# Gate matmuls per token from half the partitions into two shared banks, with VectorE's order and one GpSimd wait changed

## Chip, cores and metric

One Trainium2 chip, eight cores in two dies (cores 0 to 3 and 4 to 7). The same program runs on all eight, each with its own 1024 of 8192 tokens. The time is that of the slowest core on the device, in microseconds.

## What is computed

The reference adds two blocks to the input. The first is attention in a window of five tokens. The second chooses experts by product keys: a query per token, eight heads, the eight best of 64 keys on each of two sides, then the eight best of the 64 pairs. So each token has 64 chosen experts out of 4096, each with a gate.

```python
sc, pk = jax.lax.top_k(all_scores, K)
indices = jnp.take_along_axis(all_idx, pk, axis=-1)
wd = down[indices]
hmid = jnp.einsum('bnd,bnhkd->bnhk', inputs, wd)
hmid = jax.nn.sigmoid(sc) * jax.nn.gelu(hmid, approximate=False)
wu = up[indices]
return jnp.einsum('bnhk,bnhkd->bnd', hmid, wu)
```

## The kernel before

The kernel doesn't gather rows. It multiplies every token with all 4096 columns of down, applies Gelu, multiplies with a dense grid of gates that is zero where an expert isn't chosen, and multiplies with all of up.

Stages: attention over 34 windows of tokens comes first. Then, from 249.5 us on, four groups of 256 tokens go through the expert stage, in rounds of 16 steps, with a software pipeline over the groups. In round r, `experts` runs on every engine for s_ = 0 to 15: choices for group r+2 (`choice_scores` on TensorE, L769; `choices` on VectorE, one of eight parts per step, so 128 tokens in eight steps), first products and Gelu of group r+2 (`hidden`, L817 and L970), gates of group r+1, and second products of group r (`add_up`, L799). Round -1 has no `add_up`, round 2 has neither choices nor `hidden`, round 3 only `add_up`.

The gates of a unit q of 16 tokens are made so. The 64 codes of a token (row 0 to 127, column 0 to 31 of the 4096 experts) are turned with a transpose, so that partition p holds a chosen expert. 128 partitions hold two tokens, one in partitions 0 to 63 and one in 64 to 127 (`side`). VectorE writes one-hots of the row (`rows_hot`) and of the column (`cols_hot`, both L1343), and multiplies the column one-hots with the gates (`cols_gate`, L1354); a gate is kept as a 16-bit part and a 16-bit remainder (PARTS = 2). `gates(q)` on TensorE (L829) multiplies rows by gated columns, which sums over the 64 chosen experts. Since both tokens of a partition pair go through one matmul, gate_parts has a zero block for the other token: 2 x 2 slots, of which half are zero. `weigh(q)` on VectorE (L1374) multiplies the unit's block of grid with the sums in PSUM.

GpSimd computes the fp32r remainder of the weighed grid for `add_up` (`split_weights`, L608), after ScalarE rounded it (L993).

The order on each engine is the order of the code; there are waits on semaphores between engines. Those that matter here:

`one_hots(q)` waits for `gates(q - 2)`, whose tiles it overwrites; `gates(q)` for the one-hots and gated parts of q and, since two banks are used in turn, for `weigh(q - 2)`; `weigh(q)` for `gates(q)`; `add_up` for GpSimd's split of its step.

In step s_ of round r VectorE handles the product of unit 16(r+1) + s_ - 1 and the one-hots and gated parts of unit 16(r+1) + s_ + 1, and TensorE the gates of unit 16(r+1) + s_. Where rows below speak of a round, its stretch runs from the first product (L1374) of a group to that of the next; round -1 begins with unit 0.

## Time and profile before

| | us |
|---|---|
| median of 3 runs | 571.23 (570.26 to 571.94) |
| profiled execution, time | 568.8 |
| its span, slowest core (core 0) | 567.0 |
| spans of the eight cores | 556.7 to 567.0 |
| VectorE busy in the span of core 0 | 499.2 (88%) |
| TensorE (matmul) busy | 482.6 (85%) |
| ScalarE busy | 294.3 (52%) |
| GpSimd busy | 244.1 (43%) |

The busy time of a pipelined engine is the time in which at least one of its instructions is under way. VectorE's busy time holds also the time in which an instruction has begun and can't proceed. A timeline row gives an instruction's start and length; the next one on the same engine may start a little before its end, so that the distance of starts is what an instruction costs in a stream. TensorE's clock is given as granted, a share of 2.4 GHz.

### The profile page before, as it was taken

How to read it: one execution, taken by the hardware profiler on the slowest of the kernel's cores; microseconds unless marked ns; L12 is line 12 of the kernel's file. 1: busy time of each engine (PE TensorE's matmuls, PEld its weight loads, DVE VectorE, ACT ScalarE, POOL GpSimd, SP SyncE). 2: the span in 40 equal slices, each digit the busy share in tenths (PEclk: the TensorE clock that was granted, in tenths of full speed). 3: DMA queues.
4: the chain of work that ended last, by engine and by line, in shares of the span. 5: the costliest groups of instructions: out<-in, count | busy, mean ns of one | idle time of the engine just before them, and what ended most of it. 6: DMA issues, size and time to landing. Idle time of an engine off the chain costs nothing.

```text
span 567.0 us, 12679 instructions; the slowest of 8 cores (556.7 to 567.0 us)
## 1 busy us (share of the span) xinstructions
PE 482.6 (85%) x4216; PEld 441.4 (78%) x4216; DVE 499.2 (88%) x1978; ACT 294.3 (52%) x728; POOL 244.1 (43%) x204
## 2 busy tenths in 40 slices
PE   4699799999999999797766879899698897776797
PEld 3699699898999898685565767779687697776697
DVE  2689799999988999849999999999999999999843
ACT  2389789999988887236622333423423243122232
POOL 3206588787866776208600003413433243363300
PEclk9599989999999999799899979999999999899999
DMA  6023665547432320046442242425343353233263
GB/s 175 30 73 110 211 177 177 185 134 234 140 119 74 124 95 1 20 129 217 160 153 86 76 116 90 167 76 168 113 131 113 113 150 93 75 93 94 94 173 107
DMA packets 46673, 69.01 MB, mean 122 GB/s; under 512 B 5264, under 2 KB 21648, under 8 KB 46608
## 3 DMA queue, kind: packets, MB, share of 16 engines
q1 hardware_dynamic: 46064, 67.67, 38.9%
q8 instruction: 34, 0.56, 0.4%
q10 hardware_dynamic: 544, 0.52, 0.3%
q14 instruction: 31, 0.25, 0.1%
HBM read 56.64 MB, written 11.53 MB: 120 GB/s over the span
## 4 chain that ended last, share of the span: by engine, by line
DVE 59%; PE 24%; issue 7%; DMA 3%; SPq 2%; ACT 2%; DVEq 1%; POOL 0%; ACTq 0%
DVE cols_gate L1354 9%; DVE rows_hot L1343 8%; PE bank L799 5%; DVE topi L1276 4%; PE bank L817 4%; DVE cols_hot L1343 4%; PE bank L706 3%; DVE flat L1128 3%; DVE grid L1374 3%; PE bank L691 3%; DVE top L1270 2%; DVE bst L1143 2%; DVE flat L1172 2%; DVE flat L1192 2%; PE bank L721 2%
## 5 line engine op out<-in xcount | busy, mean ns | idle before, releaser
L608 POOL TENSOR_TENSOR wgt_lo<-grid,wgt_hi 128x512 fp32r<-128x512 f32 x48 | 68.9, 1438 | 139.8 <-ACT wgt_hi L993 139.8
L993 ACT ACTIVATE wgt_hi<-grid 128x512 fp32r<-128x512 f32 x64 | 40.4, 631 | 84.9 <-PE bank L799 81.5
L799 PE MATMUL bank<-up_hi,wgt_hi 128*128 128x256 f32 x256 | 78.3, 306 | 6.8 <-POOL wgt_lo L608 3.7
L817 PE MATMUL bank<-ln_hi,down_hi 128*128 128x256 f32 x256 | 79.1, 309 | 3.8 <-DMA down_lo<-down_lo_scratch 2.2
L829 PE MATMUL bank<-cols_gate,rows_hot 128*128 128x64 f16 x1024 | 42.6, 195 | 39.2 <-DVE cols_gate L1354 28.1
L817 PE MATMUL bank<-ln_lo,down_hi 128*128 128x256 f32 x256 | 74.6, 291 | 0.0
L817 PE MATMUL bank<-ln_hi,down_lo 128*128 128x256 f32 x256 | 74.4, 291 | 0.0
L829 PEld LDWEIGHTS bank<-cols_gate,rows_hot 128*128 128x128 f16 x1024 | 36.0, 99 | 48.1 <-issue 47.0
L799 PE MATMUL bank<-up_hi,wgt_lo 128*128 128x256 f32 x256 | 72.6, 284 | 0.0
L970 ACT ACTIVATE grid<-bank 128x512 f32<-128x512 f32 x64 | 38.1, 597 | 66.1 <-PE bank L817 64.8
L799 PE MATMUL bank<-up_lo,wgt_hi 128*128 128x256 f32 x256 | 72.4, 283 | 0.0
L691 PE MATMUL bank<-ln_hi,wgt_lo 128*128 128x256 f32 x272 | 59.7, 304 | 7.7 <-ACT flat L879 3.9
L1354 DVE TENSOR_TENSOR cols_gate<-cols_hot,gate_parts 128x1024 f16<-128x1024 f16 x64 | 58.0, 906 | 0.1
L579 POOL TENSOR_TENSOR room<-room,flat 128x512 f32<-128x512 f32 x31 | 39.7, 1282 | 41.5 <-DVE flat L1172 41.5
L706 PE MATMUL bank<-wgt_hi,ln_hi 128*128 128x258 f32 x272 | 55.4, 301 | 0.9 <-DVE flat L1232 0.9
L817 PEld LDWEIGHTS bank<-ln_hi,down_hi 128*128 128x128 f32 x256 | 51.4, 201 | 6.1 <-DMA down_lo<-down_lo_scratch 3.3
L799 PEld LDWEIGHTS bank<-up_hi,wgt_hi 128*128 128x128 f32 x256 | 48.9, 191 | 8.9 <-POOL wgt_lo L608 3.9
L1343 DVE TENSOR_TENSOR rows_hot<-iota_rows,codesT 128x1024 f16<-128x1024 f16 x64 | 55.7, 870 | 0.2 <-PE bank L829 0.2
L691 PEld LDWEIGHTS bank<-ln_hi,wgt_lo 128*128 128x128 f32 x272 | 45.1, 193 | 12.5 <-DVE ln_lo L1184 12.0
L817 PEld LDWEIGHTS bank<-ln_lo,down_hi 128*128 128x128 f32 x256 | 51.4, 201 | 1.2 <-issue 1.2
L817 PEld LDWEIGHTS bank<-ln_hi,down_lo 128*128 128x128 f32 x256 | 51.2, 200 | 0.0
L799 PEld LDWEIGHTS bank<-up_lo,wgt_hi 128*128 128x128 f32 x256 | 48.9, 191 | 0.2 <-issue 0.2
(150 smaller groups left out, 1380.0 us busy)
## 6 DMA issues: line engine op xcount, KB each, us to landing
down_lo<-down_lo_scratch SPq DMA_DIRECT2D x64, 256.0 KB, 3.0
up_lo<-up_lo_scratch SPq DMA_DIRECT2D x64, 256.0 KB, 2.7
flat<-x_tiles SPq DMA_DIRECT2D x34, 256.0 KB, 2.7
grid<-down_t SPq DMA_DIRECT2D x16, 256.0 KB, 4.5
down_lo_scratch<-down_lo SPq DMA_DIRECT2D x16, 256.0 KB, 3.5
grid<-up_c SPq DMA_DIRECT2D x16, 256.0 KB, 4.0
up_lo_scratch<-up_lo SPq DMA_DIRECT2D x16, 256.0 KB, 2.5
flat<-w_query SPq DMA_DIRECT2D x4, 512.0 KB, 4.3
```

Of the source, the lines that this page charges most:

```text
L579: g.tensor_tensor(acc_mid[:, 0, :], acc_mid[:, 0, :], l2, ALU.add).then_inc(stats_added, 1)
L608: g.tensor_tensor(wgt_lo[s_ % 2][:, :, :].rearrange(tokens, b=ST), grid[d // ST % 2][:, :, s_, :, :].rearrange("p b c t -> p c b t"), wgt_ ...
L691: last = mm(ps_g[:, m, :], w, x_, start=(t_ == 0), stop=(t_ == len(terms) - 1))
L706: last = mm(ps_v[b], x_, w, start=(t_ == 0), stop=(t_ == len(terms) - 1))
L799: last = mm(ps_y[:, u, :], w, t_, start=(s_ == 0 and m == 0), stop=(s_ == ST - 1 and m == len(terms) - 1))
L817: last = mm(ps_hid[s_ % 2][:, c * GT:(c + 1) * GT], w, x_, start=(m == 0), stop=(m == len(terms) - 1))
L829: last = mm(ps_gate[s_ % 2][:, j * 2 * HK:(j + 1) * 2 * HK], rows_hot[s_ % 2][:, j // 2, :, j % 2], cols_gate[s_ % 2][:, 2 * m:2 * m + 2, ...
L970: a(grid[d // ST % 2][:, :, d % ST, :, :].rearrange("p b c t -> p c b t"), ps_hid[d % 2][:, :].rearrange("p (c b t) -> p c b t", c=CS, b=S ...
L993: a(wgt_hi[s_ % 2][:, :, :].rearrange(tokens, b=ST), grid[r % 2][:, :, s_, :, :].rearrange("p b c t -> p c b t"), ACT.Copy).then_inc(wgt_r ...
L1276: v.max_index(topi[:, p * NH + h, :], top[:, p * NH + h, :], ps_sim[p][:, h * NK:(h + 1) * NK]).then_inc(topi_ready, 1)
L1343: last = v.tensor_tensor(hits[s_ % 2][:, :, :, :], iota[:, :, :].unsqueeze(1).broadcast_to(shape), codesT[u][:, a_, j:j + PS].rearrange("p ...
L1354: v.tensor_tensor(cols_gate[s_ % 2][:, :, :, :, :], cols_hot[s_ % 2][:, :, :, :].unsqueeze(1).broadcast_to(shape), gate_parts[u][:, s_ % T ...
```

## The change

Gates are computed per token. Each matmul takes the 64 partitions of one token (`side`) and writes 32 columns: even tokens into one bank, odd ones into a second. `gateT`, `gate_parts` and `cols_gate` lose the zero block. Both banks are used by every unit, and `gates(q)` waits for `weigh(q - 1)`. VectorE's step is in the order product, one-hots, gated parts, choices. GpSimd's `split_weights` waits for the gated parts of its step. The memsets of `gateT` and `gate_parts` go.

```diff
@@ -142,12 +142,12 @@
-        gateT = [sb(f"gateT{i}", [P, TS, 2, PS]) for i in range(2)]
-        gate_parts = [sb(f"gate_parts{i}", [P, TS, PARTS * 2, PS], f16) for i in range(2)]
+        gateT = [sb(f"gateT{i}", [P, TS, PS]) for i in range(2)]
+        gate_parts = [sb(f"gate_parts{i}", [P, TS, PARTS, PS], f16) for i in range(2)]
-        cols_gate = [sb(f"cols_gate{i}", [P, PARTS * 2, PS // 2, HK, 2], f16) for i in range(2)]
+        cols_gate = [sb(f"cols_gate{i}", [P, PARTS, PS // 2, HK, 2], f16) for i in range(2)]
@@ -210,7 +210,9 @@
-        bank = [ctx.enter_context(nc.psum_tensor(f"bank{i}", [P, 512], f32)) for i in range(8)]
+        bank = [ctx.enter_context(nc.psum_tensor(f"bank{i}", [P, 512], f32)) for i in range(5)]
+        both = ctx.enter_context(nc.psum_tensor("both", [P, 2, 512], f32))
+        bank += [both[:, 0, :], both[:, 1, :], ctx.enter_context(nc.psum_tensor("bank7", [P, 512], f32))]
@@ -229,7 +231,7 @@
-        ps_gate = [bank[5], bank[6]]
+        ps_gate = both[:, :, 0:PS * HK].rearrange("p h (j n) -> p h j n", j=PS)
@@ -542,9 +544,6 @@
-            for u in range(2):
-                g.memset(gateT[u][:, :, :, :], 0.0)
-                g.memset(gate_parts[u][:, :, :, :], 0.0)
@@ -604,6 +603,7 @@
                 wait(pool, y_done, d - 1)
+                wait(pool, first_ready, min(d + ST + 2, ST * GROUPS))
@@ -613,7 +613,7 @@
-                g.tensor_tensor(gate_parts[u][:, :, 2:4, :], gateT[u][:, :, :, :], gate_parts[u][:, :, 0:2, :],
+                g.tensor_tensor(gate_parts[u][:, :, 1, :], gateT[u][:, :, :], gate_parts[u][:, :, 0, :],
@@ -823,11 +823,12 @@
                 wait(pe, first_ready, q + 1)
-                wait(pe, gated, q - 1)
-                for j in range(PS):
+                wait(pe, gated, q)
+                for t in range(2 * PS):
+                    j, side = t // 2, slice(t % 2 * (P // 2), (t % 2 + 1) * (P // 2))
-                        last = mm(ps_gate[s_ % 2][:, j * 2 * HK:(j + 1) * 2 * HK], rows_hot[s_ % 2][:, j // 2, :, j % 2],
-                                  cols_gate[s_ % 2][:, 2 * m:2 * m + 2, j // 2, :, j % 2], start=(m == 0), stop=(m == PARTS - 1))
+                        last = mm(ps_gate[:, t % 2, j, :], rows_hot[s_ % 2][side, j // 2, :, j % 2],
+                                  cols_gate[s_ % 2][side, m, j // 2, :, j % 2], start=(m == 0), stop=(m == PARTS - 1))
                 last.then_inc(gate_done, 1)
             def experts(half, par):
@@ -1036,8 +1037,8 @@
-                    a(gateT[u][side, :, h, :], gates_, ACT.Identity, bias=0.5 * GATE, scale=0.5 * GATE)
-                    last = a(gate_parts[u][side, :, h, :], gates_, ACT.Identity, bias=0.5 * GATE, scale=0.5 * GATE)
+                    a(gateT[u][side, :, :], gates_, ACT.Identity, bias=0.5 * GATE, scale=0.5 * GATE)
+                    last = a(gate_parts[u][side, :, 0, :], gates_, ACT.Identity, bias=0.5 * GATE, scale=0.5 * GATE)
@@ -1350,7 +1351,7 @@
-                shape = [P, PARTS * 2, PS // 2, HK, 2]
+                shape = [P, PARTS, PS // 2, HK, 2]
@@ -1370,8 +1371,8 @@
-                block_ = grid[g % 2][:, b, :, :, :].rearrange("p s c t -> p (s c) t")
-                v.tensor_tensor(block_, block_, ps_gate[b % 2][:, :].rearrange("p (t n) -> p n t", n=HK),
+                block_ = grid[g % 2][:, b, :, :, :].rearrange("p s c (j h) -> p (s c) j h", h=2)
+                v.tensor_tensor(block_, block_, ps_gate[:, :, :, :].rearrange("p h j n -> p n j h"),
             def experts(half, par):
@@ -1381,15 +1382,14 @@
-                    if is_group(g):
-                        one_hots(ST * g + b, 2 * g + b // TS, b)
+                    if is_group(g):
+                        one_hots(ST * g + b, 2 * g + b // TS, b)
+                        first_parts(ST * g + b, 2 * g + b // TS, b)
-                    if is_group(g):
-                        first_parts(ST * g + b, 2 * g + b // TS, b)
```

VectorE in round 1, step 2 and the start of step 3, before (grid<-grid,bank is `weigh`, top<-bank the choice `best_keys`):

```order
L1343 TENSOR_TENSOR rows_hot<-iota_rows,codesT 128x1024 [waits gate_done]
L1343 TENSOR_TENSOR cols_hot<-iota_cols,codesT 128x256
L1374 TENSOR_TENSOR grid<-grid,bank 128x512 [waits gate_done]
L1354 TENSOR_TENSOR cols_gate<-cols_hot,gate_parts 128x1024 [waits hits_ready]
L1270 MAX top<-bank 128x8 [waits sim_done]
L1270 MAX top<-bank 128x8 x7
L1270 MAX top<-bank 128x8 [waits sim_done]
L1270 MAX top<-bank 128x8 x2
L1343 TENSOR_TENSOR rows_hot<-iota_rows,codesT 128x1024 [waits gate_done]
L1343 TENSOR_TENSOR cols_hot<-iota_cols,codesT 128x256
L1374 TENSOR_TENSOR grid<-grid,bank 128x512 [waits gate_done]
```

and with the change:

```order
L1375 TENSOR_TENSOR grid<-grid,both 128x512 [waits gate_done]
L1344 TENSOR_TENSOR rows_hot<-iota_rows,codesT 128x1024 [waits gate_done]
L1344 TENSOR_TENSOR cols_hot<-iota_cols,codesT 128x256
L1355 TENSOR_TENSOR cols_gate<-cols_hot,gate_parts 128x512 [waits hits_ready]
L1271 MAX top<-bank 128x8 [waits sim_done]
L1271 MAX top<-bank 128x8 x7
L1271 MAX top<-bank 128x8 [waits sim_done]
L1271 MAX top<-bank 128x8 x2
L1375 TENSOR_TENSOR grid<-grid,both 128x512 [waits gate_done]
L1344 TENSOR_TENSOR rows_hot<-iota_rows,codesT 128x1024 [waits gate_done]
L1344 TENSOR_TENSOR cols_hot<-iota_cols,codesT 128x256
```

The product stands ahead of the one-hots instead of behind them, cols_gate has half its elements, and the choices come right behind it.

TensorE, the last matmuls of `hidden`, `gates` and the first of `add_up` in round 0, before:

```order
L817 MATMUL bank<-ln_lo,down_hi 128x256
L817 MATMUL bank<-ln_hi,down_lo 128x256
L829 MATMUL bank<-cols_gate,rows_hot 128x64 [waits gated,first_ready,hits_ready]
L829 MATMUL bank<-cols_gate,rows_hot 128x64 x15
L799 MATMUL bank<-up_hi,wgt_hi 128x256 [waits up_in3,wgt_split]
L799 MATMUL bank<-up_lo,wgt_hi 128x256
L799 MATMUL bank<-up_hi,wgt_lo 128x256
```

and with the change:

```order
L817 MATMUL bank<-ln_lo,down_hi 128x256
L817 MATMUL bank<-ln_hi,down_lo 128x256
L830 MATMUL both<-cols_gate,rows_hot 128x32 [waits gated,first_ready,hits_ready]
L830 MATMUL both<-cols_gate,rows_hot 128x32 x31
L799 MATMUL bank<-up_hi,wgt_hi 128x256 [waits up_in3,wgt_split]
L799 MATMUL bank<-up_lo,wgt_hi 128x256
L799 MATMUL bank<-up_hi,wgt_lo 128x256
```

One `gates` has 32 matmuls of 32 columns in the place of 16 of 64.

GpSimd, the end of round -1 and rounds 0 to 2, before:

```order
L616 TENSOR_TENSOR gate_parts<-gateT,gate_parts 128x8x16 [waits ct_read]
L616 TENSOR_TENSOR gate_parts<-gateT,gate_parts 128x8x16 [waits ct_read,first_ready]
L608 TENSOR_TENSOR wgt_lo<-grid,wgt_hi 128x512 [waits wgt_rounded] x2
L608 TENSOR_TENSOR wgt_lo<-grid,wgt_hi 128x512 [waits y_done,wgt_rounded] x3
L616 TENSOR_TENSOR gate_parts<-gateT,gate_parts 128x8x16 [waits ct_read,first_ready]
L608 TENSOR_TENSOR wgt_lo<-grid,wgt_hi 128x512 [waits y_done,wgt_rounded] x8
L616 TENSOR_TENSOR gate_parts<-gateT,gate_parts 128x8x16 [waits ct_read,first_ready]
```

and with the change:

```order
L616 TENSOR_TENSOR gate_parts<-gateT,gate_parts 128x8x8 [waits ct_read]
L616 TENSOR_TENSOR gate_parts<-gateT,gate_parts 128x8x8 [waits ct_read,first_ready]
L608 TENSOR_TENSOR wgt_lo<-grid,wgt_hi 128x512 [waits first_ready,wgt_rounded] x2
L608 TENSOR_TENSOR wgt_lo<-grid,wgt_hi 128x512 [waits first_ready,y_done,wgt_rounded] x3
L616 TENSOR_TENSOR gate_parts<-gateT,gate_parts 128x8x8 [waits ct_read,first_ready]
L608 TENSOR_TENSOR wgt_lo<-grid,wgt_hi 128x512 [waits first_ready,y_done,wgt_rounded] x8
L616 TENSOR_TENSOR gate_parts<-gateT,gate_parts 128x8x8 [waits ct_read,first_ready]
```

No instruction moves; each wgt_lo also waits for first_ready, and gate_parts has half its elements.

## Rows read from the trace of the kernel before

**Rows 1.** Span and mean granted clock of cores 0 and 2.
```profile
core 0: 567.0 us, clock 0.964
...
core 2: 557.3 us, clock 0.926
```
**Rows 2.** VectorE groups: count, busy us, mean ns, idle before.
```profile
L1354 DVE TENSOR_TENSOR cols_gate<-cols_hot,gate_parts 128x1024 f16<-128x1024 f16 x64 | 58.0, 906 | 0.1
L1343 DVE TENSOR_TENSOR rows_hot<-iota_rows,codesT 128x1024 f16<-128x1024 f16 x64 | 55.7, 870 | 0.2 <-PE bank L829 0.2
```
**Rows 3.** Core 0, rounds -1 to 2: us, busy PE, PEld, DVE, ACT, POOL, clock.
```profile
288.50:348.80 60.30, 45.20 (x481) 38.89 (x480) 58.44 (x232) 17.25 (x40) 4.41 (x4) 0.94 0.34 101
348.80:419.20 70.40, 60.96 (x631) 55.41 (x630) 68.56 (x234) 24.62 (x52) 22.57 (x18) 1.00 0.37 117
419.20:491.40 72.20, 60.80 (x673) 57.10 (x672) 70.53 (x232) 24.23 (x50) 24.77 (x19) 1.00 0.39 119
491.40:534.60 43.20, 31.71 (x390) 29.11 (x389) 42.61 (x62) 9.81 (x20) 21.06 (x15) 0.92 0.33 99
```
**Rows 4.** Core 2, the same columns, rounds -1 to 1.
```profile
284.90:345.10 60.20, 48.54 (x470) 41.47 (x470) 58.34 (x232) 17.00 (x39) 3.99 (x4) 0.78 0.30 96
345.10:415.50 70.40, 69.33 (x642) 63.68 (x641) 65.88 (x233) 25.10 (x52) 21.84 (x18) 0.81 0.38 122
415.50:480.60 65.10, 62.61 (x674) 59.81 (x673) 63.32 (x233) 24.24 (x50) 26.43 (x19) 0.93 0.38 127
```
**Rows 5.** Timeline, VectorE, round -1: start us, us, instruction.
```profile
299.05 0.67 DVE L1343 TENSOR_TENSOR rows_hot<-iota_rows,codesT 128x1024 f16<-128x1024 f16 x1
299.64 0.28 DVE L1343 TENSOR_TENSOR cols_hot<-iota_cols,codesT 128x256 f16<-128x256 f16 x1
299.84 0.68 DVE L1374 TENSOR_TENSOR grid<-grid,bank 128x512 f32<-128x512 f32 x1
300.44 0.68 DVE L1354 TENSOR_TENSOR cols_gate<-cols_hot,gate_parts 128x1024 f16<-128x1024 f16 x1
301.04 0.35 DVE L1270 MAX8 top<-bank 128x8 f32<-128x64 f32 x2
```
**Rows 6.** Timeline, VectorE and GpSimd, round 1.
```profile
434.76 1.62 DVE L1354 TENSOR_TENSOR cols_gate<-cols_hot,gate_parts 128x1024 f16<-128x1024 f16 x1
434.57 1.27 POOL L608 TENSOR_TENSOR wgt_lo<-grid,wgt_hi 128x512 fp32r<-128x512 f32 x1 [2.70 <-ACT wgt_hi L993]
```
**Rows 7.** Timeline, VectorE, round 2.
```profile
508.91 0.68 DVE L1343 TENSOR_TENSOR rows_hot<-iota_rows,codesT 128x1024 f16<-128x1024 f16 x1
509.51 1.37 DVE L1343 TENSOR_TENSOR cols_hot<-iota_cols,codesT 128x256 f16<-128x256 f16 x1
...
512.00 1.79 DVE L1343 TENSOR_TENSOR rows_hot<-iota_rows,codesT 128x1024 f16<-128x1024 f16 x1
```
**Rows 8.** Timeline, TensorE, round 0: last product, gates, next products.
```profile
383.26 0.28 PE L817 MATMUL bank<-ln_hi,down_lo 128*128 128x256 f32 x1
383.38 0.66 PE L829 MATMUL bank<-cols_gate,rows_hot 128*128 128x64 f16 x16
383.87 0.36 PE L799 MATMUL bank<-up_hi,wgt_hi 128*128 128x256 f32 x1
...
386.80 0.38 PE L829 MATMUL bank<-cols_gate,rows_hot 128*128 128x64 f16 x7
```
**Rows 9.** Timeline, TensorE, round 1, gates around choice scores.
```profile
446.11 0.64 PE L829 MATMUL bank<-cols_gate,rows_hot 128*128 128x64 f16 x16 [1.24 <-issue]
...
452.95 0.23 PE L829 MATMUL bank<-cols_gate,rows_hot 128*128 128x64 f16 x2
```
**Rows 10.** Core 0, round 2, one gates() group, columns as in rows 3.
```profile
492.78:493.60 0.82, 0.82 (x16) 0.82 (x17) 0.71 (x2) 0.00 (x0) 0.75 (x1) 0.50 0.75 182
```
**Rows 11.** Timeline, TensorE of core 2, round 0, granted clock 0.81.
```profile
364.66 0.69 PE L829 MATMUL bank<-cols_gate,rows_hot 128*128 128x64 f16 x16 [1.07 <-issue]
...
368.48 0.71 PE L829 MATMUL bank<-cols_gate,rows_hot 128*128 128x64 f16 x16
```

## Prediction

> **What bounds the kernel now.** I read the cores first, then VectorE's groups, then the busy time round by round, then single units in the timeline. A unit is one gates() with the work around it; a round has 16 of them.
>
> The cores end at different times and clocks: core 0 after 567.0 us at a mean granted clock of 0.964, core 2 after 557.3 us at 0.926 [rows 1]. The slower clock has the shorter span, so TensorE's rate does not set the end today. VectorE's idle time before its two costliest groups is 0.1 and 0.2 us over 64 instructions each [rows 2]. Core 0's rounds -1, 0, 1 and 2 take 60.3, 70.4, 72.2 and 43.2 us, with VectorE busy 58.4, 68.6, 70.5 and 42.6 of them. TensorE is busy 61.0 of 70.4 in round 0 [rows 3]. VectorE bounds core 0, and TensorE stands less than 10 us a round behind.
>
> Part of VectorE's busy time is waiting. In round -1, where GpSimd has nearly nothing to do, its unit starts at 0.59, 0.20, 0.60 and 0.60 us distance: rows, columns, product, gated parts [rows 5]. In round 1 a gated part started at 434.76 lasts 1.62 us, until GpSimd's split of 434.57 to 435.84 is over [rows 6]. Over all 64 units rows_hot means 870 ns and cols_gate 906 ns, against 0.67 and 0.68 us undisturbed [rows 2, 5]. Rounds 0 and 1 have the same VectorE work as round -1 and 10.1 and 12.1 us more of its time [rows 3]: that is the price of these collisions.
>
> Core 2 is another case. At granted clock 0.81 its round 0 has TensorE busy 69.3 of 70.4 us; round 1, at 0.93, takes 65.1 us [rows 4]. Two bounds thus lie close together, and which one decides differs by core.
>
> **The change, part by part.** (1) cols_gate shrinks from 1024 to 512 elements. By the distances, 1024 elements of 16 bits cost 0.60 us and 256 cost 0.20 us [rows 5], so 0.133 us per 256 and 0.067 fixed: 512 cost 0.33 us. That is 0.27 us a unit, 4.3 us of VectorE a round.
>
> (2) GpSimd's split waits for first_parts of the same iteration. Behind that come the choices (maximum and index searches) and the product, which I saw at the same length whether GpSimd was running or not; the split, some 1.3 us [rows 6], lies beside them. Collisions stay where the choice is itself an elementwise operation between two tiles (pair, pick_keys, encode) or shorter than the split: I estimate 2.5 us per eight units, 5 a round, against 10 to 12 today. Behind the waiting split stand the other splits and the gate remainders; add_up waits for it. The split starts when iteration s has its gated parts, and add_up needs it an iteration later, behind VectorE's product and gates: hidden while a unit lasts over 1.3 + 1.4 us. Without that cover it would cost up to 1.3 us a unit.
>
> (3) The product now comes first, and one pair of banks serves every unit, so gates(q) waits for product q-1 rather than q-2. TensorE can run less far ahead. Gates and product in turn need about 0.6 + 0.8 + 0.2 us, below either engine's unit, so the loop does not bind; where choice_scores (3.4 us: 6.84 from gates to gates against 3.42 without them [rows 8, 9]) stand between gates, VectorE waits a little more: 1 us a round.
>
> (4) Sixteen matmuls of 64 columns become 32 of 32 columns from half the partitions. This decides. Today the sixteen occupy 383.38 to 383.87, 0.49 us or 31 ns each [rows 8]; in a stretch at granted clock 0.50 they take 0.82 us or 51 ns each [rows 10]. Sixty-four columns are 26.7 ns at 2.4 GHz and 53.3 at 1.2, so the pace follows columns, with about 4 ns beside them at full clock. If that holds at 32 columns, a group takes 32 x (13.3 + 4) = 0.56 us. If the pace of a matmul stays 31 ns it takes 0.99. No row shows 32 columns or half the partitions. I take the middle, 0.78: 0.29 us more a unit. The Trainium skill, page TensorE: Matmul & The Clock Gate, section "Wait — 56ns, not 53.3ns?", says that starts of matmuls never come closer than about 25 ns; by it a group takes an estimated 0.80 us. The 31 ns of the rows don't contradict it.
>
> (5) The remainder (128x8x8 instead of 128x8x16), the missing memsets: GpSimd is busy 4 to 25 us of each round [rows 3], cost and gain nothing; were that cover gone, under 1 us. The product reads two banks in turn; today it reads with a stride and costs 0.60 us [rows 5]. I take no change; the other end is twice that.
>
> **The sum.** A TensorE-bound unit of 3.42 us (gates at 383.38, next at 386.80 [rows 8]) becomes 3.71. Round 0 or 1 then needs 16 x 3.71 + 2 x 3.42 for choice scores + 1.1 for turned codes and group input (my estimate) = 67.3 us on TensorE, and on VectorE 58.4 - 4.3 + 5 + 1 = 60. So the bound passes to TensorE.
>
> Core 0: round -1, free of GpSimd, -4. Round 0 70.4 to 67.5, -3; round 1 72.2 to 67.5, -4.5. Round 2 has units of 3.1 us (rows_hot at 508.91 and 512.00, with 0.7 to 1.1 us of waiting in each [rows 7]); new: 1.73 of work, and the split, started behind the gated parts, covers 0.6 by the product and blocks rows_hot for 0.9 more, 2.7. Nine units gain 0.4 and a few early ones of 2 us lose 0.7: -1.5. Core 0: 567.0 - 13 = 554.
>
> Core 2: round -1 (60.2 us at granted clock 0.78 [rows 4]) -3.5, round 2 -2. Round 0 at 0.81 is TensorE's: unit 3.82 us (364.66 to 368.48 [rows 11]), plus 0.29, 16 times: +4.8. Round 1, half of it at 0.81: +4.5. Sum +3.8: 557.3 + 3.8 = 561. So the slowest core becomes one of the 0.92 group, provided that it is granted the same clock, and the chip gains 567.0 - 561.1 = 5.9 us. The profiled execution took 568.8 us, 1.8 over its span; the median of the runs is 571.2, 2.4 above that. Forecast: 571.2 - 5.9 = 565.3, say **565 us**.
>
> **Rivals.**
> A. The half-partition matmuls overlap, or go by columns: 0.56 us a group, +0.07 a unit. Core 2: -3.5 + 1.1 + 1 - 2 = 554; core 0 about 547. Time 554 + 4.2 = 558. For it: the pace at two clocks. Against: at 32 columns the fixed part may be larger than 4 ns.
> B. Each matmul keeps 31 ns: 0.99 us a group, +0.5 a unit: core 2 -3.5 + 8.4 + 8 - 2 = 568; 572 us, no change.
> C. TensorE empties its pipe when it goes from full to half partitions and back. A product is 0.28 us long and its successor starts 0.12 later [rows 8], so an empty pipe costs 0.16, twice a unit: +0.32 on 0.78, and 5 us in each of rounds 0 and 1 more than forecast: 575, slower. The decisive point is a group of about 0.97 us, where core 2 reaches 567. With a wait at each of the 16 changes of side as well, the group would pass 1.5 us and the time 588. For it: nothing in the trace mixes the two. The Trainium skill, TensorEngine Tiling (Array Packing), section "Key Properties", states that changing the tiling mode drains TensorE; no run here shows it yet.
> D. The product with two banks costs 1.2 us instead of 0.6: 9.6 us a round on VectorE; core 0 then -4 + 9.6 in round -1, about 70 us in rounds 0 and 1, +8 in round 2: 578. Against it: the stride of today is free.
> E. The wait moves the collisions but does not remove them (pick and encode hit each time): TensorE is the bound anyway, so 566.
>
> **Chances.** Forecast with E 0.37, A 0.24, B 0.15, C 0.17 (0.05 of it near 588), D 0.07. A measurement of this kernel tells about 0.3%, 1.7 us, from no change. Faster: 0.58 (A and 0.34 of the forecast, whose slow end is within 0.3%); same: 0.15 (that end and most of B); slower: 0.27 (C, D and the rest of B). The range for eight in ten reaches from A to C and D: 554 to 582 us. The forecast's own range, for groups of 0.7 to 0.9 us, is 562 to 569.
>
> **What would show it.** cols_gate at 0.4 us long and mean rows_hot near 0.75 confirm (1) and (2). From a gates row to the next product: 0.78 us confirms (4), 0.56 is A, 0.99 B; a gap before the first or behind the last matmul is C. L1375 at 0.68 confirms (5). Round 0 of core 0 near 67.5 us with TensorE busy nearly all of it, and round 0 of core 2 near 75, confirm the passing of the bound. I am wrong if the group's length is off by 0.2 us, since each 0.1 us is 3 us of the time, or if the low cores are granted another clock when TensorE has more to do.

## The result and the profile after

The changed kernel takes 550.07 us (547.80 to 551.22, 4 runs) against 570.75 us (569.64 to 571.94, 4 runs) of the kernel before on the same chip: ratio 0.9631, 95% interval 0.9599 to 0.9663, so 21 us faster. The forecast of 565 had the direction, but not the size, and 550 lies below its range. A second measurement on another chip gave 549.23 us, ratio 0.9647 (0.9625 to 0.9668). Times here and below are medians of all executions, while ratios leave out those in which the chip was in its slower state.

The cores of the profiled execution (549.96 us), to be read beside [rows 1]: none is granted a mean clock near 0.92.

```profile
core 0: 543.9 us, clock 0.975
...
core 2: 545.2 us, clock 0.962
...
core 4: 548.2 us, clock 0.956
```

The rounds -1 to 2 of core 0, from first product to first product, with the columns of [rows 3]:

```profile
284.20:342.30 58.10, 43.04 (x720) 36.06 (x721) 54.71 (x232) 15.92 (x38) 2.22 (x3) 0.94 0.35 101
342.30:408.10 65.80, 65.08 (x924) 58.49 (x924) 59.98 (x232) 25.75 (x54) 22.78 (x18) 1.00 0.44 132
408.10:470.70 62.60, 61.00 (x910) 56.26 (x909) 59.02 (x232) 24.77 (x51) 22.30 (x18) 1.00 0.46 134
470.70:511.10 40.40, 33.31 (x651) 29.64 (x651) 38.67 (x65) 9.83 (x20) 19.07 (x15) 0.96 0.39 106
```

Beside [rows 3] they are 2.2, 4.6, 9.6 and 2.8 us shorter. TensorE is busy 65.1 of 65.8 us in round 0 and 61.0 of 62.6 in round 1, while VectorE's busy time there fell from 68.6 and 70.5 to 60.0 and 59.0: in these two rounds the bound has passed to TensorE. Rounds -1 and 2 stay nearer to VectorE's, busy 54.7 of 58.1 and 38.7 of 40.4 us.

The two elementwise operations that stood in the way, over rounds 0 and 1 alone (32 units), before and then after; columns as in [rows 2]:

```profile
L1354 DVE TENSOR_TENSOR cols_gate<-cols_hot,gate_parts 128x1024 f16<-128x1024 f16 x32 | 34.3, 1073 | 0.0
L1343 DVE TENSOR_TENSOR rows_hot<-iota_rows,codesT 128x1024 f16<-128x1024 f16 x32 | 24.0, 749 | 0.2 <-PE bank L829 0.2
```

```profile
L1344 DVE TENSOR_TENSOR rows_hot<-iota_rows,codesT 128x1024 f16<-128x1024 f16 x32 | 22.0, 688 | 0.0
L1355 DVE TENSOR_TENSOR cols_gate<-cols_hot,gate_parts 128x512 f16<-128x512 f16 x32 | 13.6, 425 | 1.8 <-DVE cols_hot L1344 0.5
```

The gated part fell from 1073 to 425 ns: 0.25 us of it is its smaller size (0.68 against 0.43 undisturbed), 0.4 us are collisions with GpSimd that have gone. The 0.69 and 0.42 of single instructions are now also the means, so these two hardly meet the split in rounds 0 and 1. Part of the collisions moved instead of going: in the same two rounds `room` of 128x256 means 1273 ns instead of 292 (4 of them), `room` of 128x1024 1578 instead of 1135 (4), `pos` 592 instead of 191 (8), 9 us together. The Trainium skill, SBUF — State Buffer, section "Who interferes with whom", states that a VectorE instruction with two SBUF inputs contends with a GpSimd instruction that reads SBUF; the trace agrees: cols_gate is lengthened to 1.62 us over a split [rows 6], the product, with one input in PSUM, never is (at most 686 ns in the 64 before, 689 in the 64 after).

A unit of VectorE in round -1 on core 0, to be read beside [rows 5]:

```profile
295.14 0.67 DVE L1375 TENSOR_TENSOR grid<-grid,both 128x512 f32<-128x512 f32 x1
295.73 0.68 DVE L1344 TENSOR_TENSOR rows_hot<-iota_rows,codesT 128x1024 f16<-128x1024 f16 x1
296.33 0.28 DVE L1344 TENSOR_TENSOR cols_hot<-iota_cols,codesT 128x256 f16<-128x256 f16 x1
296.65 0.43 DVE L1355 TENSOR_TENSOR cols_gate<-cols_hot,gate_parts 128x512 f16<-128x512 f16 x1
296.99 0.49 DVE L1271 MAX8 top<-bank 128x8 f32<-128x64 f32 x3
```

cols_gate costs 0.34 us instead of 0.60, but starts 0.32 behind cols_hot instead of 0.20: it waits for a semaphore that the instruction just ahead of it sets. Before, the product stood between the two.

TensorE's gates in round 0 of core 4, to be read beside [rows 8]:

```profile
366.51 0.57 PE L830 MATMUL both<-cols_gate,rows_hot 64*128 64x32 f16 x32
...
369.84 0.28 PE L817 MATMUL bank<-ln_hi,down_lo 128*128 128x256 f32 x1
370.06 0.57 PE L830 MATMUL both<-cols_gate,rows_hot 64*128 64x32 f16 x32
370.55 0.39 PE L799 MATMUL bank<-up_hi,wgt_hi 128*128 128x256 f32 x1
370.78 0.29 PE L799 MATMUL bank<-up_lo,wgt_hi 128*128 128x256 f32 x1
```

From the first gate matmul to the next product it is 0.49 us, as before, though there are 32 matmuls: 15.3 ns each. The group starts 0.22 behind the last product (0.12 before), and the second product comes 0.23 behind the first (0.20 before). So a unit of 3.42 us became 3.55 (366.51 to 370.06), not 3.71.

### The profile page after: what moved, and what is told of

Read it like the earlier page. It is cut to its first block, busy times and chain, and to the rows that moved or that the text cites. A ratio compares the mean times of both kernels' runs of the same rounds, so it can differ in the third digit from the quotient of the medians.

```text
span 548.2 us, 14725 instructions; the slowest of 8 cores (541.6 to 548.2 us)
## 1 busy us (share of the span) xinstructions
PE 488.0 (89%) x5240; PEld 441.4 (81%) x5240; DVE 469.3 (86%) x1978; ACT 295.0 (54%) x728; POOL 237.5 (43%) x200
## 4 chain that ended last, share of the span: by engine, by line
PE 45%; DVE 40%; issue 5%; ACT 3%; DMA 3%; POOL 1%; SPq 1%; DVEq 1%; POOLq 0%; ACTq 0%
PE bank L799 15%; PE bank L817 10%; PE bank L769 4%; DVE rows_hot L1344 4%; PE both L830 3%; DVE grid L1375 3%; DVE flat L1129 3%; PE bank L706 3%; DVE bst L1144 3%; PE bank L691 2%; DVE flat L1173 2%; DVE topi L1277 2%; DVE flat L1193 2%; DVE ln_lo L1185 2%; DVE bst L1137 2%
## 5 line engine op out<-in xcount | busy, mean ns | idle before, releaser
L608 POOL TENSOR_TENSOR wgt_lo<-grid,wgt_hi 128x512 fp32r<-128x512 f32 x48 | 64.5, 1345 | 126.7 <-DVE cols_gate L1355 104.6
L994 ACT ACTIVATE wgt_hi<-grid 128x512 fp32r<-128x512 f32 x64 | 40.4, 631 | 69.9 <-PE bank L799 68.9
L817 PE MATMUL bank<-ln_lo,down_hi 128*128 128x256 f32 x256 | 75.3, 294 | 0.0
L830 PEld LDWEIGHTS both<-cols_gate,rows_hot 64*128 64x128 f16 x2048 | 31.1, 94 | 34.5 <-issue 30.2
L830 PE MATMUL both<-cols_gate,rows_hot 64*128 64x32 f16 x2048 | 36.7, 174 | 23.8 <-DVE grid L1375 23.0
L706 PE MATMUL bank<-wgt_hi,ln_hi 128*128 128x258 f32 x272 | 53.3, 293 | 0.9 <-DVE flat L1233 0.9
L1344 DVE TENSOR_TENSOR rows_hot<-iota_rows,codesT 128x1024 f16<-128x1024 f16 x64 | 52.6, 822 | 0.0
L1375 DVE TENSOR_TENSOR grid<-grid,both 128x512 f32<-128x512 f32 x64 | 43.2, 675 | 8.9 <-PE both L830 6.7
```

The lines of the kernel that those rows point to most:

```text
L608: g.tensor_tensor(wgt_lo[s_ % 2][:, :, :].rearrange(tokens, b=ST), grid[d // ST % 2][:, :, s_, :, :].rearrange("p b c t -> p c b t"), wgt_ ...
L706: last = mm(ps_v[b], x_, w, start=(t_ == 0), stop=(t_ == len(terms) - 1))
L817: last = mm(ps_hid[s_ % 2][:, c * GT:(c + 1) * GT], w, x_, start=(m == 0), stop=(m == len(terms) - 1))
L830: last = mm(ps_gate[:, t % 2, j, :], rows_hot[s_ % 2][side, j // 2, :, j % 2], cols_gate[s_ % 2][side, m, j // 2, :, j % 2], start=(m == 0 ...
L994: a(wgt_hi[s_ % 2][:, :, :].rearrange(tokens, b=ST), grid[r % 2][:, :, s_, :, :].rearrange("p b c t -> p c b t"), ACT.Copy).then_inc(wgt_r ...
L1344: last = v.tensor_tensor(hits[s_ % 2][:, :, :, :], iota[:, :, :].unsqueeze(1).broadcast_to(shape), codesT[u][:, a_, j:j + PS].rearrange("p ...
```

## The experiments

Ratios are to the kernel before, run on the same chip, with 95% intervals.

| | us | ratio |
|---|---|---|
| gates alone | 564.96 | 0.9927 (0.9901 to 0.9953) |
| order and GpSimd's wait alone | 559.77 | 0.9834 (0.9806 to 0.9861) |
| changed, without GpSimd's wait | 565.5 | 0.9943 (0.9922 to 0.9964) |
| changed, with the old order | 556.88 | 0.9788 (0.9765 to 0.9810) |
| before, one hand-over | 577.18 | 1.0131 (1.0102 to 1.0160) |
| before, 32 columns | 568.99 | 0.9976 (0.9949 to 1.0003) |
| changed, full rows, two banks | 555.16 | 0.9745 (0.9726 to 0.9764) |
| changed, sides apart | 559.94 | 0.9846 (0.9823 to 0.9869) |
| changed, each gate matmul twice | 564.1 | 0.9908 (0.9883 to 0.9933) |
| before, each gate matmul twice | 565.6 | 0.9932 (0.9910 to 0.9954) |
| columns first, first time | 554.66 | 0.9755 (0.9732 to 0.9779) |
| columns first, second time | 544.9 | 0.9568 (0.9548 to 0.9587) |
| scores in two steps | 546.33 | 0.9591 (0.9568 to 0.9614) |
| both of these | 542.97 | 0.9521 (0.9495 to 0.9548) |

### The change in two halves

**Gates alone**: the changed kernel's gates, banks and hand-over, with VectorE in the old order and no new wait on GpSimd.

> The changed gates (half partitions, two banks, gated parts of 512 elements) with VectorE's order of before (one-hots, product, gated parts) and without GpSimd's new wait. Theory X (VectorE's collisions with GpSimd and its gated parts were the cost, TensorE bounds only once both are gone): VectorE saves 0.27 us a unit where nothing else holds it, collisions stay, so rounds -1, 0, 1 and 2 give 2 to 4 us each: about 560 us, mean rows_hot and cols_hot as long as before. Rival Y (TensorE and its hand-over decided, the order and the wait add nothing): about 550 us, as the whole change.

**Order and wait alone**: the kernel before with the new order and GpSimd's wait.

> The kernel before with VectorE's new order (product, one-hots, gated parts, choices) and GpSimd's new wait, gates as before. Theory X: collisions fall from some 10 us in each of rounds 0 and 1 to about 4, and round 2 loses 0.4 us a unit, against 0.13 us a unit for gated parts that now follow the one-hots at once: about 561 us. Rival Z (the wait only moves the collisions): 570 us, no change, with the mean of cols_gate or rows_hot still near 0.9 us.

Alone they bring 0.7% and 1.7%, 4 and 9 us; together 21. With the gates alone, VectorE's rows_hot waits 17.8 us for TensorE's gates on core 0 (0.2 before, [rows 2]), and rounds 0 and 1 still take 70.2 and 70.4 us there; I had expected 560 us and it takes 565. With order and wait alone they take 66.9 and 65.3, with cols_gate at a mean of 706 ns instead of 906. Most of what the shorter gated part saves is lost while collisions and hand-over set the rounds.

**Without the wait**, one line taken out of the changed kernel:

```diff
-                wait(pool, first_ready, min(d + ST + 2, ST * GROUPS))
```

> The changed kernel without GpSimd's new wait. Theory X: splits start when ScalarE is done, collisions with one-hots and gated parts return, VectorE's rounds 0 and 1 are again 68 us or more against 65.8 and 62.6 now: 556 to 560 us. Rival Y: TensorE bounds anyway, 550 to 551 us.

**With the old order**, the wait kept:

```diff
...
+                        one_hots(ST * g + b, 2 * g + b // TS, b)
...
-                    if is_group(g):
-                        one_hots(ST * g + b, 2 * g + b // TS, b)
-                        first_parts(ST * g + b, 2 * g + b // TS, b)
...
+                        first_parts(ST * g + b, 2 * g + b // TS, b)
```

> The changed kernel with VectorE's order of before (one-hots, product, gated parts), the wait kept. Theory X: the product stands again between the column one-hots and the gated parts, which saves 0.13 us a unit of waiting in round -1 (2 us); rounds 0 and 1 are TensorE's and stay; in round 2 rows_hot starts into the split at once and is held its whole 1.3 us instead of 0.7, 0.3 to 0.5 us a unit or 4 to 6 us: 551 to 554 us. Rival W (the order is what gives TensorE its hand-over, gates wait for the product): rounds 0 and 1 get 1 us a unit longer, over 565 us.

Taken out of the changed kernel, the wait costs 3.1% (0.9943 against 0.9631), about 18 us and more than either theory had: without it cols_hot and cols_gate mean 556 and 549 ns on core 5, the slowest, in place of 320 and 439 on core 0 of the changed kernel, and rounds 0 and 1 of core 5 take 71.3 and 69.3 us. The order is worth 1.6%, 9 us, where I had expected 1 to 4. VectorE's groups with the old order (core 0), where the last column tells why:

```profile
L1344 DVE TENSOR_TENSOR rows_hot<-iota_rows,codesT 128x1024 f16<-128x1024 f16 x64 | 55.5, 867 | 14.3 <-PE both L830 14.3
L1375 DVE TENSOR_TENSOR grid<-grid,both 128x512 f32<-128x512 f32 x64 | 43.3, 677 | 1.9 <-PE both L830 1.9
```

Gates, then product, then the next gates are a chain once one pair of banks serves all units. With the one-hots ahead of the product, they lengthen that chain. It is paid mostly in round 2, which takes 46.4 us on core 0 instead of 40.4; there these two groups wait 7.5 us for the gates, against 0.8 in the changed kernel. Rounds 0 and 1 take 67.1 and 62.5, against 65.8 and 62.6.

### The hand-over by itself

```diff
-                wait(pe, gated, q - 1)
+                wait(pe, gated, q)
```

> The kernel before with one wait changed: gates(q) waits for product q-1, not q-2; the banks stay as they are. It is the price of the hand-over through one pair of banks by itself. The prediction put it at 1 us a round. By the changed kernel's round -1, where units over the choice scores take 4.0 to 6.5 us for 3.4 and 4.5 to 6.9 for 5.4, it is 2 to 4 us in round -1, and as much in rounds 0 and 1: ratio 1.01 to 1.02. If it is only 1 us a round: 1.00 to 1.005.

The time of the kernel before rises by 1.3%, 7.5 us. Of the idle time ahead of TensorE's gates on core 0, 47.8 of 49.2 us now end with the product (before, 28.1 of 39.2 ended with the gated parts):

```profile
L829 PE MATMUL bank<-cols_gate,rows_hot 128*128 128x64 f16 x1024 | 42.8, 195 | 49.2 <-DVE grid L1374 47.8 <-DVE cols_gate L1354 1.0
```

But core 0 loses next to nothing by it. The cores of this execution:

```profile
core 0: 566.5 us, clock 0.970
...
core 2: 574.9 us, clock 0.919
core 3: 575.7 us, clock 0.923
```

In the executions of the kernel before on this chip, cores with a mean clock above 0.94 have a median span of 565.1 us and those below it 558.6. With the one wait changed they have 567.1 and 573.5 (three executions). So the hand-over costs 2 us on a core at full clock, where rounds -1 to 1 of core 0 change by +1.2, +2.7 and -2.2 us, and 15 us on a core that is granted 0.81 for part of the time. The 7.5 us are what is left between the slowest cores of the two kernels, which are cores of different clocks. The other way, two units at once in the halves of both banks, wasn't tried.

### What sets the pace of the gate matmuls

**32 columns, all else as before**: each matmul of the kernel before as two of half its columns, from all 128 partitions.

```diff
-                    for m in range(PARTS):
-                        mm(ps_gate[s_ % 2][:, j * 2 * HK:(j + 1) * 2 * HK], ..., cols_gate[s_ % 2][:, 2 * m:2 * m + 2, ...
+                    for h, m in [(h, m) for h in range(2) for m in range(PARTS)]:
+                        mm(ps_gate[s_ % 2][:, (2 * j + h) * HK:(2 * j + h + 1) * HK], ..., cols_gate[s_ % 2][:, 2 * m + h, ...
```

> The kernel before with each gate matmul of 64 columns done as two of 32 columns, all 128 partitions and one bank at a time: 32 matmuls a group. What lets the changed group take 0.49 us? If its pace goes by columns (a fixed part near 2 ns), the group here takes 0.49 to 0.56 us too. If it is the two halves of the partitions that overlap, the full-height group takes 0.8 to 1.0 us, and the time rises by 3 us for each 0.1 us, in as far as TensorE bounds: up to 580 us.

```profile
386.04 0.28 PE L817 MATMUL bank<-ln_hi,down_lo 128*128 128x256 f32 x1
386.16 0.97 PE L829 MATMUL bank<-cols_gate,rows_hot 128*128 128x32 f16 x32
386.97 0.36 PE L799 MATMUL bank<-up_hi,wgt_hi 128*128 128x256 f32 x1
```

0.81 us, 25.3 ns each. Columns alone don't give 15 ns. The time didn't move, but not because TensorE had room. Two opposite effects meet in it, as the cores show:

```profile
core 2: 569.2 us, clock 0.914
...
core 4: 557.0 us, clock 0.969
```

Against the kernel before on this chip (medians of spans as above, 558.6 us for cores with a mean clock below 0.94, 565.1 for the others), the slowed cores went up to 565.3 and the others down to 558.2 (nine executions). Core 2 is TensorE's in round 0, busy all of 75.3 us (core 2 before: 70.4, [rows 4]). Core 4 takes 68.4 and 67.1 us in rounds 0 and 1, where core 0 took 70.4 and 72.2 [rows 3]. That no mean clock was below 0.96 happened in one execution of ten, and it took 562.75 us. An unchanged time is here a balance of the clocks that were granted, and not a price of nothing.

**Sides apart**: the changed kernel, all 16 matmuls of the lower partitions (first bank) ahead of the 16 of the upper ones (second bank). It ran twice.

```diff
-                    j, side = t // 2, slice(t % 2 * (P // 2), (t % 2 + 1) * (P // 2))
+                    j, at = t % PS, t // PS
+                    side = slice(at * (P // 2), (at + 1) * (P // 2))
```

> The changed kernel with the 16 matmuls of the upper partitions behind the 16 of the lower, not pairs in turn. If the halves overlap, the group gets longer than 0.49 us (0.8 to 1.0), some 10 us in the time. If the pace is by columns, nothing changes: 0.49 to 0.5 us and 550 us.

> The changed kernel with the 16 upper-partition gate matmuls behind the 16 lower ones, a second time, because in the first run pairs of cores were granted 0.81 of the clock. There the group took 0.82 us instead of 0.49, 0.33 us a unit, and a core that was not slowed had a span of 551.8 us where the changed kernel has 541.6 to 548.2. Theory 1 (TensorE ends the rounds of the changed kernel, so what the group takes is paid in most of the 80 units): 550 plus a third to nearly all of 26 us, 556 to 572, with 560 the likeliest. That would mean that the step of the prediction that gave the group 0.78 us explains 6 us or more of the 15 us by which the forecast missed. Theory 2 (VectorE ends the rounds and TensorE has room of 0.3 us a unit): 549 to 552, and the miss lies elsewhere.

```profile
372.67 0.28 PE L817 MATMUL bank<-ln_hi,down_lo 128*128 128x256 f32 x1
372.88 0.89 PE L831 MATMUL both<-cols_gate,rows_hot 64*128 64x32 f16 x32
373.70 0.39 PE L799 MATMUL bank<-up_hi,wgt_hi 128*128 128x256 f32 x1
```

0.82 us again, and the gap of 0.21 ahead of it is still there. In the first measurement two to six cores of every execution had a mean clock of 0.85 to 0.92, and it took 568.56 us (567.67 to 581.69); its profiled execution took 568.51 us, with spans of 563 to 567 us on the six slowed cores and 552 and 556 on the other two. In the second, with no such core, it took 559.94 us. There round 0 of core 4 is 70.1 us long instead of 65.8, with TensorE busy 69.9.

**Full rows, two banks**: the runs so far changed the side and the bank together. This one keeps the change of bank every two matmuls but reads all partitions, so that each sum holds both tokens of a pair.

```diff
...
-  ... rows_hot[s_ % 2][side, j // 2, :, j % 2], ... cols_gate[s_ % 2][side, m, ...
+  ... rows_hot[s_ % 2][:, j // 2, :, j % 2], ... cols_gate[s_ % 2][:, m, ...
```

> The changed kernel with each of its 32 gate matmuls reading all 128 partitions instead of the 64 of its token; they still have 32 columns and still change the bank every two matmuls (each sum then holds both tokens of the pair, which is another value). This parts two things that went together so far: change of bank and change of partition half. Theory 1 (the halves overlap because they use different rows of the array): full rows can't overlap, the group takes about 0.81 us at 25 ns each, as with 32 columns of full rows in one bank, and the time is 560 us, as with the sides apart. Theory 2 (the change of bank is what frees the pace): the group stays at 0.49 us and the time at 550. In both the 0.1 us pause before the group shows whether it belongs to the change from full to half rows: gone (first gates 0.12 behind the last product) if so.

```profile
376.93 0.28 PE L817 MATMUL bank<-ln_hi,down_lo 128*128 128x256 f32 x1
377.06 0.97 PE L830 MATMUL both<-cols_gate,rows_hot 128*128 128x32 f16 x32
377.87 0.37 PE L799 MATMUL bank<-up_hi,wgt_hi 128*128 128x256 f32 x1
...
380.81 0.97 PE L830 MATMUL both<-cols_gate,rows_hot 128*128 128x32 f16 x32
```

With full rows the group takes 0.81 us, whether the bank changes or not, so the change of bank alone doesn't give the pace; of all groups here only those that change from one partition half to the other go at 15 ns a matmul. In these each half also writes a bank of its own. Halves in turn into one bank weren't run, so whether the two banks are needed as well stays open. And the gap of 0.22 is 0.13 with full rows: some 0.1 us is the price of going from full to half rows. The Trainium skill, TensorE: Matmul & The Clock Gate, section "The mechanism", describes such matmuls of different row groups as overlapping in the array; the trace agrees, by a pace of 15.3 ns with the halves in turn and 25.6 ns with them apart. The Trainium skill, same page TensorE: Matmul & The Clock Gate, section "Wait — 56ns, not 53.3ns?", which the forecast weighed, has starts never closer than some 25 ns: true here at 25.3 and 25.6 ns, and not where halves alternate. The price of 0.1 us agrees with TensorEngine Tiling (Array Packing) of the Trainium skill, section "Key Properties", by which a change of tiling mode drains TensorE.

**Each gate matmul twice**, in the changed kernel and in the one before; the gate sums come out doubled.

```diff
-                    for m in range(PARTS):
+                    for m, rep_ in [(m, k) for m in range(PARTS) for k in range(2)]:
...
```

> The changed kernel with each of its 32 gate matmuls issued twice (the second adds to the first, so the gate sums are doubled): TensorE's group goes from 0.49 to about 0.98 us at 15.3 ns each, and nothing else changes on any engine. Theory 1 (TensorE ends the rounds): 0.49 us in 80 units is 39 us of work, of which half or more is paid: 570 to 589. Theory 2 (VectorE ends them): under 555. If two matmuls in a row on the same bank and partitions no longer overlap, each pair has 25 ns for a matmul of its own and the group is nearer 1.2 us.

> The kernel before with each of its 16 gate matmuls issued twice (gate sums doubled): TensorE's group from 0.49 to 0.98 us and nothing else changed. Theory 1 (VectorE with its collisions ends the rounds of before, TensorE has 10 us of room a round): the 0.49 us a unit is mostly hidden, under 5 us in all, 569 to 575. Theory 2 (TensorE already ends the rounds of before): half of 31 us or more, 585 or over. The changed kernel with its group longer by 0.43 us paid 15 us.

In the changed kernel the group grows to 0.92 us (14.4 ns each, with four in a row on each side) and the time by 2.8%, 16 us. I had expected 570 to 589, worked out for 80 units where the kernel has 64; more than half of the 64 x 0.43 us is paid, as the theory of a bounding TensorE has it. Round 0 of core 4 is TensorE's:

```profile
346.40:418.00 71.60, 71.56 (x1435) 65.03 (x1435) 60.46 (x232) 25.77 (x54) 22.19 (x18) 1.00 0.40 124
```

In the kernel before the same edit, 0.5 us more in each of 64 units, makes it 0.7% *faster*; I had expected no change to 5 us slower. VectorE's groups (core 5) point to the reason:

```profile
L1354 DVE TENSOR_TENSOR cols_gate<-cols_hot,gate_parts 128x1024 f16<-128x1024 f16 x64 | 51.1, 798 | 0.1
L1343 DVE TENSOR_TENSOR rows_hot<-iota_rows,codesT 128x1024 f16<-128x1024 f16 x64 | 49.4, 772 | 3.0 <-PE bank L829 3.0
```

Beside [rows 2] both means are 0.1 us lower, while that of cols_hot is 0.1 us higher (507 ns against 408), so a net 0.1 us a unit has gone. The gain lies in round 1 (68.1 us against 72.2 on core 0 before), for round 0 is now TensorE's, busy all of its 69.8 us. The same goes with a slower TensorE in two other places: in the kernel before the cores at 0.81 have the shorter spans [rows 1, 4], and 32 columns made cores at full clock 7 us shorter. My reading is that a later TensorE lets the splits fall beside other instructions of VectorE; no run moves the splits alone to show it.

### The clock, and what is left on the table

**Columns first**: in the changed kernel the column one-hots go ahead of the row ones and have a semaphore of their own.

```diff
-                for hits, iota, a_ in ((rows_hot, iota_rows, 0), (cols_hot, iota_cols, 1)):
+                for hits, iota, a_ in ((cols_hot, iota_cols, 1), (rows_hot, iota_rows, 0)):
...
-                last.then_inc(hits_ready, 1)
+                    last.then_inc(hits_ready if a_ == 0 else cols_ready, 1)
...
-                wait(dve, hits_ready, q + 1)
+                wait(dve, cols_ready, q + 1)
```

> The changed kernel with the column one-hots ahead of the row one-hots and a semaphore of their own for the gated parts, which so no longer wait for the instruction right before them. In the changed kernel the gated part starts 0.32 us behind the column one-hots, against 0.20 for a follower that doesn't depend on them. Expected: 0.12 us a unit less in rounds -1 and 2, 3 to 4 us; in rounds 0 and 1 only where VectorE bounds, 0 to 4 us more: 543 to 547 us at a before of 570.8, ratio near 0.955. Rival (TensorE bounds everything that matters, or the collision with the split lengthens by as much): ratio 0.963, as the changed kernel.

> Column one-hots first, again, beside the changed kernel. By its cores at full clock (spans 543 and 544 us against 541.6 to 548.2) it is worth 2 us or less in rounds 0 and 1 and 3 to 4 us in rounds -1 and 2: 3 us faster than the changed kernel of the same call. If TensorE took it all back: the same time.

The two measurements of one kernel differ by 10 us, and its cores tell why. In the first (core 0, round 0, then core 2, round 0) cores were granted 0.81 in pairs:

```profile
343.80:416.20 72.40, 72.40 (x924) 64.77 (x922) 57.78 (x232) 25.53 (x54) 22.09 (x18) 0.81 0.39 121
```

```profile
344.30:409.70 65.40, 64.86 (x924) 58.35 (x923) 58.41 (x232) 25.79 (x54) 22.48 (x18) 1.00 0.45 133
```

Core 0 has the span 551.6 us at a mean clock of 0.924, core 2 544.0 at 0.969. In the second measurement the profile shows no such core (all at 0.961 or more) and the chip takes 544.9 us. Since the kernel before shows such cores as well, with the shorter spans [rows 1, 4], it isn't the change that brings them. But where TensorE ends the rounds they cost 7 us and more. Beside the changed kernel on the same chip (0.9647) columns first brings 0.8%, 4.5 us: VectorE doesn't wait for its own one-hots any more (in round -1 of core 0 cols_gate starts 0.60 us behind rows_hot, which is what rows_hot costs by itself).

**Scores in two steps**: `choice_scores` issues its two banks in two steps instead of one.

```diff
...
-                    if is_group(r + 2) and s_ % TS == 0:
-                        choice_scores(2 * (r + 2) + u)
+                    if is_group(r + 2) and s_ % TS < 2:
+                        choice_scores(2 * (r + 2) + u, s_ % TS)
```

> The changed kernel with the choice scores (3.4 us of TensorE between two gates) split: the four matmuls of the first half in steps 0 and 8, those of the second in steps 1 and 9. Theory H (with one pair of banks TensorE can be one gates() ahead at most, so VectorE waits for what the 3.4 us exceed that lead): the units of 4.5 to 7 us around the scores shrink by up to 1.7 us each, 6 of them: 4 to 8 us faster than the changed kernel. Rival (TensorE's total bounds, its order doesn't matter): no change.

> Both: column one-hots first and the scores in two steps. If the waits around the scores and the wait of the gated parts are separate costs, the gains add: 7 to 11 us faster than the changed kernel. If TensorE's total bounds rounds 0 and 1, only what rounds -1 and 2 give: 3 to 5 us.

Beside the changed kernel on that chip, 0.6% for it alone and 1.3% for both (7 us): 542.97 us, the fastest kernel here, 4.8% below the one before. Alone it brings 3 us, less than the 4 to 8 expected, and both together are at the low end of 7 to 11.

## Why the prediction was wrong

The step that failed is (4), "This decides", and behind it the proviso in the sum for core 2, "provided that it is granted the same clock". The first is 6.5 of the 15 us and the second about 7.

- **(4), TensorE's group**, was sized at 0.78 us and is 0.49, with 0.13 around it. The middle was taken between 17 and 31 ns a matmul; 25 ns was right for matmuls of 32 columns on full rows, and I didn't weigh that the change also alternates the halves. Rival A named the overlap, at 0.56 us, with a chance of 0.24. The full-row kernel has about the group that I forecast (0.81, unit 3.75 us instead of 3.71) and takes 0.9745 of before, 556.6 us of the 571.2 that the forecast started from, against 550.1 for the change: this term is 6.5 of the 15 us. The 0.29 us by which it was off is more than the 0.2 that the prediction had named as its limit.
- **Core 2's clock.** The sum took the slowest core from +4.8 and +4.5 us in rounds 0 and 1 at 0.81. No core of the four runs behind the result had a mean clock below 0.956, so the term didn't arise, and with it go the 7 us by which the forecast set core 2 (561) above core 0 (554). Columns first shows its size, 7 us between cores of one execution, 10 between measurements, and the sides apart do so with a group of 0.82 us, near the one that I forecast: 568.5 us with slowed cores, 559.9 without. I estimate from these that the full-row kernel, at 556.6, would be near 564 with it. The sum was thus about right for conditions that the chip granted in one execution and not in others; one profile of before was no ground to count on them.
- **Core 0.** 554 was forecast, 544 measured. Of the 23 us that its span lost, 19.2 are in the four rounds, for which 13 were forecast. Another 4.3 lie ahead of them: its first product comes at 284.2 us instead of 288.5. The cores of one execution of before differ by 3.6 us at this place, so no part of that is shown to be the change's. With the forecast's group the full-row kernel's cores have spans of 548 to 553. Round 1 gave 9.6 us instead of 4.5, of which the unit's length explains 2.6; round 0 gave 4.6 instead of 3. The rest of round 1 was the collisions of that round, which I had capped by a TensorE bound set too high: 67.3 us, where the full-row kernel's core 0 takes 64.7 with TensorE busy 64.25.
- **(1)** saves 0.26 us as an instruction, as forecast, but half of it, 0.12, goes to the wait behind cols_hot: 0.14 a unit in round -1. Missed, and recovered by columns first.
- **(2)** has the right mechanism: the wait is the largest single part, 18 us when it is taken out. cols_gate is 0.43 long, as I said it would be. Mean rows_hot is 0.82 over all units, not the 0.75 that was to confirm this step, but 0.69 in rounds 0 and 1; the collisions left are in round 2, where rows_hot means 1308 ns, and at `room` and `pos` in rounds 0 and 1.
- **(3)**, 1 us a round, is about right for a core at full clock, where the hand-over alone costs 2 us in the kernel before, and far off for a slowed core, where it costs 15. In the changed kernel the new order, which I costed at nothing, holds it down: without it 9 us are lost. These parts can't be added; each moves the place at which the others are paid.
- **(5)** held: L1375 has a mean of 675 ns against 676. Rival D is out, and C is there at 0.1 us, a third of the price that I gave it.
- That the bound passes to TensorE held, and so, nearly, did the price of 3 us for each 0.1 us of its group: 0.33 us more for the sides apart cost 2.1% (12 us), 0.43 for the doubled matmuls 2.8% (16 us), 3.7 us for each 0.1.

What stays open is why cores are granted 0.81 in some executions and not in others, as no run here changes that at will, and whether the pace of alternating halves also needs a bank for each.

## What to carry to other kernels

Where two engines lie within some per cent of each other, cost each part against the bound that the others leave: the gates brought 4 us alone and over 11 on top of order and wait. A GpSimd operation on SBUF that collides with elementwise work can be held back by a wait until the instructions behind it don't mind it. A sum per core shouldn't rest on a granted clock seen in one execution: give both cases. And before a chip's time is read as the price of an edit, compare cores of like clock with each other: 32 columns left the time as it was, while cores at full clock became 7 us shorter and slowed ones 7 us longer.

## What was not expected of the hardware

- Matmuls of 32 columns follow each other at 25.3 ns on full rows and 25.6 ns on one half in runs of sixteen, but at 15.3 and 14.4 ns when the partition half changes every two or four, each half with a bank of its own.
- Going from full rows to half rows costs about 0.1 us, and hardly anything on the way back (0.23 against 0.20 us to the second product).
- A VectorE instruction that waits for a semaphore set by the one just ahead of it starts 0.32 us behind a 0.20 us instruction: 0.12 us.
- More work on TensorE, which wasn't the bound, made the kernel before 0.7% faster, and its cores with the lower granted clock have the shorter spans (557 against 567 us).
